# Two attention layers: scales computed first, weight rounding later, value copies behind the sums, power tables cast behind the pooling matrices

## The edit

- The query scales and biases and the key biases get a buffer for each layer. Layer 0's are computed right behind the pooling, layer 1's in the first step of layer 0.
- The centring of the context weights and the block scales of the feed-forward weights move from ahead of layer 0 into its first step; the rounding of the feed-forward weights moves to the start of the context stage.
- VectorE copies a chunk's values at the end of odd steps, behind the sums, and not at the end of even ones. TensorE makes the values of chunks 2 and 3 in steps 2 and 4, behind the mix, and not in steps 1 and 3.
- GpSimd casts and splits the power tables after the pooling matrices are finished.
- In layer 1 GpSimd clears the value buffer as soon as the feed-forward's last operands are made, and VectorE builds the one-hot table of the next stage after the first scores. One wait is added ahead of layer 1's second scores.

```diff
-        qscale, qbias, kbias = cols(G), cols(G), cols(HG)
+        qscales, qbiases, kbiases = ([cols(G) for _ in range(2)] for _ in range(3))
...
+            pool.wait_ge(a["mats"], 4)
             pool.tensor_copy(powers[:, 0:LAGS * TW], POW).then_inc(a["powers"], 1)
...
-        def ffn_weights_dve(dve):
+        def ffn_weight_steps_dve(dve):
             dve.wait_ge(l_ffn, 16)
             wb = t_ffn[:, :].rearrange("p (n b) -> p n b", b=QB)
             link(dve.tensor_reduce(wscale, wb, AX.X, ALU.max, apply_absolute_value=True))
             link(dve.tensor_scalar(wscale, wscale, 1.0 / 7.0, 1e-12, ALU.mult, ALU.max))
             link(dve.reciprocal(winv, wscale))
+
+        def ffn_weight_rounding_dve(dve):
+            wb = t_ffn[:, :].rearrange("p (n b) -> p n b", b=QB)
             link(dve.tensor_tensor(wb, wb, over(winv, 2, QB), ALU.mult))
             link(dve.tensor_scalar(t_ffn[:, :], t_ffn[:, :], MAGIC, MAGIC + 7.0, ALU.add, ALU.min))
             link(dve.tensor_scalar(t_ffn[:, :], t_ffn[:, :], MAGIC - 8.0, MAGIC, ALU.max, ALU.subtract))
             dve.tensor_tensor(wb, wb, over(wscale, 2, QB), ALU.mult).then_inc(ff["w"], 1)
...
             def scores(j):                      # attention_pe
+                if i == 1 and j == 1:
+                    pe.wait_ge(l1["h"], CH)
...
                 if 2 <= j <= PARTS + 1:
                     mix(j - 2)
-                if j % 2 and j + 3 < PARTS:
-                    values((j + 3) // 2)
+                if j in (2, 4):
+                    values(j // 2 + 1)
...
             if i == 1:                          # attention_pool
-                pool.wait_ge(l1["tok"], CH + 1)
+                pool.wait_ge(ff["o"], CH)
                 pool.memset(V_ALL, 0.0).then_inc(s["zeroed"], 1)
...
+        def attention_scales_dve(dve, i):
+            dve.wait_ge((l_attn0, l_attn1)[i], 16)
+            note(dve.tensor_scalar(kbiases[i], K["hmask"], AW[i]["bk"], None, ALU.mult))
+            link(dve.tensor_scalar(qscales[i], K["gmask"], 1.0 / float(np.sqrt(HD)), None, ALU.mult))
+            dve.tensor_scalar(qbiases[i], qscales[i], AW[i]["bq"], None, ALU.mult).then_inc(at["scales"], 1)
+
         def attention_dve(dve, i):
             s, past, w = at, passed[i], AW[i]
-            dve.wait_ge((l_attn0, l_attn1)[i], 16)
-            scale = 1.0 / float(np.sqrt(HD))
-            note(dve.tensor_scalar(kbias, K["hmask"], w["bk"], None, ALU.mult))
-            link(dve.tensor_scalar(qscale, K["gmask"], scale, None, ALU.mult))
-            dve.tensor_scalar(qbias, qscale, w["bq"], None, ALU.mult).then_inc(s["scales"], 1)
-            if i == 1:
-                hot_dve(dve, l2, IN["category"])
+            if i == 0:
+                attention_scales_dve(dve, 0)
...
                     scores(j)
+                if j == 0 and i == 0:
+                    attention_scales_dve(dve, 1)
+                    ctx_weights_dve(dve)
+                    ffn_weight_steps_dve(dve)
+                if j == 0 and i == 1:
+                    hot_dve(dve, l2, IN["category"])
                 if 1 <= j <= PARTS:
                     sums(j - 1)
...
-                if j % 2 == 0 and j + 2 < PARTS:
+                if j % 2 == 1 and j + 1 < PARTS:
                     move_v(dve, i, j // 2 + 1, 1, s["v_dve"])
...
+            ffn_weight_rounding_dve(dve)        # ctx_dve
             split(0)
...
             pooling_dve(dve)
-            ctx_weights_dve(dve)
-            ffn_weights_dve(dve)
             attention_dve(dve, 0)
```

More of the change, by code:

```diff
@@ L443, in expand @@
                 for g in range(G):
-                    act.activation(qv(Q2[j % 2])[:, :, g, :], q, ACT.Identity, bias=qbias[:, g:g + 1],
-                                   scale=qscale[:, g:g + 1])
+                    act.activation(qv(Q2[j % 2])[:, :, g, :], q, ACT.Identity, bias=qbiases[i][:, g:g + 1],
+                                   scale=qscales[i][:, g:g + 1])
                 k = bank(j % 2)[:, PT:2 * PT].rearrange("p (b s) -> p b s", b=PB)
                 for h in range(HG):
-                    ins = act.activation(qv(K2[j % 2])[:, :, h, :], k, ACT.Identity, bias=kbias[:, h:h + 1],
+                    ins = act.activation(qv(K2[j % 2])[:, :, h, :], k, ACT.Identity, bias=kbiases[i][:, h:h + 1],
                                          scale=K["hmask"][:, h:h + 1])
```

## The program it belongs to

```python
x = x + attn0(pooled(x))        # pooling: masked softmax over the 32 tokens of a sequence, one matrix per sequence
x = x + ffn(ctx(x))             # ctx: causal moving averages; ffn: 4-bit weights, 16-bit activations
x = x + attn1(own_linear(x))    # a weight matrix per sequence, chosen by an id
x = x + moe(own_linear2(x))     # again a matrix per sequence, then two rounds of experts

# attention (16 heads of 8 features; layer 0 has a window, layer 1 a bias by distance)
q, k, v = x @ wq.T + bq, x @ wk.T + bk, x @ wv.T + bv
attn = softmax(mask(q @ k.T / sqrt(8)))
out = (attn @ v) @ wo.T + bo

# weights of the ffn, blocks of 32
s  = max(max(abs(w)) / 7, 1e-12)
wq = clip(round(w / s), -8, 7) * s
```

## The kernel as it stood

| | us |
|---|---|
| median of 3 runs | 579.68 (577.4 to 579.96) |
| profiled execution, its own time | 575.81 |
| span of the profiled execution | 574.0 |
| TensorE matmul busy in the span | 433.6 (76%) |
| VectorE busy | 414.9 (72%) |
| ScalarE busy | 245.7 (43%) |
| GpSimd busy | 169.3 (29%) |

### One profiled run, no edit

The page is one execution under the profiler, slowest core; times in us unless marked ns, Lnnn a source line. Parts: engine busy times, 40 slices in busy tenths (PEclk is TensorE's granted clock), DMA queues, the critical chain, the costliest instruction groups (busy, mean ns, idle before and its releaser), DMA issues. The chain is left out here.

```text
span 574.0 us, 9774 instructions
## 1 busy us (share of the span) xinstructions
PE 433.6 (76%) x3438; PEld 336.7 (59%) x3438; DVE 414.9 (72%) x776; ACT 245.7 (43%) x410; POOL 169.3 (29%) x134
## 2 busy tenths in 40 slices
PE   2457586499698759505487768579999999999993
PEld 0144475467576644204235557458788887887882
DVE  6693899938816466597736499866778779779775
ACT  1119587262021334894603979422422224224220
POOL 6921344504818610000303155534021121111011
PEclk9858878789759879955589879778999999999998
DMA  8200000000000001111111122210000000000000
GB/s 319 102 0 2 1 1 2 1 2 1 2 0 1 1 28 45 47 42 45 46 41 34 56 61 62 57 34 1 1 1 1 1 2 0 1 21 1 18 20 18
DMA packets 20635, 16.05 MB, mean 28 GB/s; under 512 B 2288, under 2 KB 19056, under 8 KB 20208
## 3 DMA queue, kind: packets, MB, share of 16 engines
q1 hardware_dynamic: 20592, 15.48, 8.4%
HBM read 14.42 MB, written 1.05 MB: 27 GB/s over the span
## 5 line engine op out<-in xcount | busy, mean ns | idle before, releaser
L1431 ACT ACTIVATE arena<-PS,small 128x512 f32<-128x512 f32 x64 | 44.0, 688 | 117.1 <-PE PS L1356 117.0
L1371 PE MATMUL PS<-t_moe,arena 128*128 128x128 f32 x512 | 70.0, 280 | 1.6 <-DVE arena L1539 1.5
L1371 PEld LDWEIGHTS PS<-t_moe,arena 128*128 128x128 f32 x512 | 65.3, 193 | 8.4 <-DVE arena L1539 4.5
L1539 DVE SCALAR_TENSOR_TENSOR arena<-PS,t_moe,arena 128x512 f32<-128x512 f32 x64 | 48.0, 750 | 26.2 <-issue 19.1
L391 PE MATMUL PS<-arena 128*128 128x128 f32 x256 | 40.5, 324 | 22.3 <-ACT arena L448 22.3
L1559 DVE SCALAR_TENSOR_TENSOR arena<-PS,arena 128x128 f32<-128x128 f32 x192 | 53.6, 341 | 3.8 <-PE PS L1371 3.7
L1354 PE MATMUL PS<-mod_high,powers 128*128 128x512 f32 x128 | 56.0, 438 | 0.0
L495 POOL TENSOR_TENSOR arena<-arena,small 128x1024 f32<-128x1024 f32 x16 | 30.6, 1914 | 83.1 <-DVE small L526 48.5
L391 PEld LDWEIGHTS PS<-arena 128*128 128x128 f32 x256 | 39.3, 237 | 26.0 <-ACT arena L448 25.1
L1356 PE MATMUL PS<-mod_high,powers 128*128 128x512 f32 x128 | 50.8, 397 | 0.0
L1355 PE MATMUL PS<-mod_low,powers 128*128 128x512 f32 x128 | 50.3, 393 | 0.0
(11 more groups left out here) (286 smaller groups left out, 971.4 us busy)
## 6 DMA issues: line engine op xcount, KB each, us to landing
chosen<-w_subject SPq DMA_DIRECT2D x64, 64.0 KB, 1.7
chosen<-w_category SPq DMA_DIRECT2D x64, 64.0 KB, 1.8
t_moe<-moe_w SPq DMA_DIRECT2D x1, 1625.5 KB, 13.3
X<-x_fm SPq DMA_DIRECT2D x1, 1024.0 KB, 6.6
chosen<-x_tm SPq DMA_DIRECT2D x1, 1024.0 KB, 8.6
out<-arena SPq DMA_DIRECT2D x4, 256.0 KB, 2.3
t_attn<-attn SPq DMA_DIRECT2D x2, 321.5 KB, 9.4
t_ffn<-ffn_w SPq DMA_DIRECT2D x1, 576.0 KB, 10.6
```

The costliest lines, as they stand in the source:

```text
L1371: ins = pe.matmul(to[:, t * P:(t + 1) * P], HH[u % 3][:, t * P:(t + 1) * P], w, start=k >= 2 or (k == 0 and t == 0), stop=k >= 2, skip_gro ...
L1431: act.activation(SB[u % 3], bank(2 + u % 2), ACT.Silu, bias=gbias[:, k:k + 1]).then_inc(mo["s"], 1)
L1539: dve.scalar_tensor_tensor(HH[u % 3], bank(u % 2), bias, SB[u % 3], ALU.add, ALU.mult).then_inc(mo["hh"], 1)
```

## Measured

New time over old: 0.9856, so faster.

| | before | after |
|---|---|---|
| median of 14 runs each, us | 579.99 (574.64 to 586.37) | 575.63 (564.97 to 580.15) |
| ratio, without the longest runs | | 0.9856, 95% interval 0.9815 to 0.9898 |
| profiled execution: time / span, us | 575.81 / 574.0 | 576.61 / 574.8 |

The runs of each kernel spread over 12 to 15 us, and the ratio leaves out those over 1.5% above the fastest of the same kernel (4 of 14 before, 9 of 14 after), so it shows more than the medians do (0.9925). The profiled execution of the changed kernel is longer than its median, so the two traces are not compared as wholes but stage by stage.

A forecast was written before the change was run, and what follows sets the result against it. It took VectorE, nearly back to back after each attention layer's bad opening, as the bound, with weight loads behind layer 1 capping gains. 7.5 + 3.5 = 11 us off 579.7 us gave 569 us, range 564 to 575 us.

The forecast's parts named there:

- The opening gains 4.0 us because a small product stops waiting for GpSimd: Pooling: with the cast behind the matrices it ends some 3.6 us earlier; scales ahead of the weights give another 0.4 us.
- Filling VectorE's 8.28 us gap is worth 3.5 us of layer 0: Layer 0: moved scale and weight work fills VectorE's idle 8.28 us, about 1.5 us stays idle, 3.5 us gained.
- its way to the other side: Both layers: later value matmuls delay ScalarE some 2.3 us per chunk; slow TensorE clock eats the gain: 583 us; slower 0.02.
- The rounding costs nothing ahead of the context stage: Context stage's start: 4.2 us of weight rounding fits into the 6.12 us that VectorE waits there.
- Layer 1 starts 4 us sooner, gains 3 us by order, and 3.5 us of that count: Layer 1: earlier scales and clearing plus reordering give 7 us; the next stage's weight loads let 3.5 us count.
- the transfers' start doesn't move against layer 1: Weight loads for the stage behind layer 1: their start stays fixed against it, so at most 3.6 us counts.
- Everything behind layer 0 keeps its length: Stages behind layer 0: the forecast's sum holds no term for them except layer 1's 3.5 us.

The follow-up runs named there:

- half the last loads: The changed kernel with only 32 of the 64 weight matrices loaded for the stage behind layer 1; 573.23 us against 576.78 us before the change, ratio 0.9878.

## Review

### Why the prediction was right in direction, and which step of it failed

What made the kernel faster is the earlier start and the earlier end of layer 0, and nothing in layer 1. Only the scales first, the weight steps later and the cast behind the matrices, with all else as before, took the kernel from 579.5 to 571.4 us (ratio 0.9897); with the new order of copies in layer 0 as well, and layer 1 as before, it took 566.95 us against 576.78 us (0.9813). The whole change took 575.6 us against 580.0 us by medians, at a ratio on record of 0.9856.

The forecast was 569 us, 564 to 575, by a sum of 11 us: 4.0 at the opening, 3.5 in the rest of layer 0, 3.5 in layer 1. Applied to the median before, the ratio gives 571.6 us; the plain median, 575.63 us, lies just above the range. That the total came so near owes something to luck: one term of it gave nothing, while layer 0 can give more than its 7.5 us. With layer 1 as before, layer 0's last residual came 9.8 us earlier, 1.3 us of them because eight matmuls early in the pooling, which the change doesn't touch, took 4.85 us and not 6.13 us.

- *The opening gains 4.0 us because a small product stops waiting for GpSimd.* Right in mechanism and size: the product fell from 3.04 to 0.17 us, an operation ahead of it from 1.57 to 0.69 us, and the first expansion moved from 43.29 to 38.89 us. What wasn't said is that the parts need each other. With only the cast moved the matrices came 3.7 us earlier and the first expansion 0.8 us later, since the scales then stood behind weight work that GpSimd's cast and subtraction blocked.
- *Filling VectorE's 8.28 us gap is worth 3.5 us of layer 0.* The mechanism held, the size went with TensorE's clock. From the first expansion to the last residual the layer took 76.9 us before, 76.0 us in two traces of the changed kernel, 74.4 us with half the last loads (the same instructions up to there), 73.0 us with layer 1 put back, and 71.3 us with nothing but the copies changed. In the changed kernel's own trace, then, the term was 0.9 us and not 3.5. There the values of chunk 2, now behind the mix, took 2.07 and 2.08 us at a granted clock of 0.50, and the next residual waited 1.41 us for an output behind them; with layer 1 put back the same matmuls ran at 1.00 (2.4 GHz), took 1.12 and 1.16 us, and that wait was gone. The forecast had named the later value matmuls and a slow clock as its way to the other side. It had ScalarE wait for them, which it did (1.58 us), and its exponential came 2.6 us after its operands were ready; but VectorE got to that exponential only later and without a wait. What VectorE did wait for was the output projection, which the forecast didn't name.
- *The rounding costs nothing ahead of the context stage.* Right: 2.3 of 6.1 us stayed idle.
- *Layer 1 starts 4 us sooner, gains 3 us by order, and 3.5 us of that count.* This step failed. The attention did get 5.2 us shorter (from 74.0 to 68.8 us between the last token output and its last residual), and nothing arrived: in the changed kernel TensorE waited 3.76 us for the weight loads, and its next 64 matmuls took 3.64 us instead of 1.95 us. The room was put at the 3.6 us between the end of the last row of the loads (379.24 us) and the old start (382.91 us). But such a row is the issue of a load and not its transfer. The last load's row and its line in the profile's list of transfers (its last number is the time from issue to landing, in us), before and then after the change:

```profile
378.89 0.34 SPq L1693 DMA_DIRECT2D chosen<-w_category  x1
chosen<-w_category SPq DMA_DIRECT2D x1, 64.0 KB, 2.3
```

```profile
381.09 0.34 SPq L1704 DMA_DIRECT2D chosen<-w_category  x1
chosen<-w_category SPq DMA_DIRECT2D x1, 64.0 KB, 1.8
```

So the last weights landed at about 381.2 us before, and the room was 1.7 us. In the changed kernel they landed at about 382.9 us, and TensorE started at 382.95 us. That the transfers' start doesn't move against layer 1 was right; but layer 1 itself began later. The loads are issued behind the token stage, which lasted 9.9 us instead of 8.6 us, so they began 1.4 us later, and their issue took 72.3 us instead of 71.5 us. The later landing used up the whole room. With half of the loads the wait was gone and the stretch from the last token output to the first expert matmul fell from 81.2 to 74.8 us: the loads set the start. With layer 1 put back the kernel was no slower (ratio 0.9813).
- *Everything behind layer 0 keeps its length.* Not so in the traces of the changed kernel. The context stage, the same instructions, took 77.4 to 77.6 us in six kernels and 82.5 us in both traces of the changed one. The window over the stage in the changed kernel, and below it in the same kernel with half of the last loads, where nothing differs up to there (span of the window, its length, busy time of TensorE, its weight loads, VectorE, ScalarE and GpSimd, each with its number of instructions, then TensorE's granted clock and two figures on the transfers):

```profile
121.44:203.98 82.54, 70.50 (x360) 53.80 (x358) 46.74 (x60) 19.69 (x30) 39.97 (x32) 0.77 0.00 1
```

```profile
120.14:197.78 77.64, 65.91 (x360) 50.10 (x358) 46.68 (x60) 19.71 (x30) 40.01 (x32) 0.82 0.00 1
```

Only the busy time of TensorE and its weight loads differs, with the granted clock (0.77 against 0.82). These 5 us eat the gain of layer 0 in the profiled execution. Why isn't settled: nothing that runs up to there differs between these two kernels. But it doesn't look like chance alone. The mean granted clock of the whole execution was 0.825 to 0.845 in 24 of the changed kernel's 26 runs, 0.832 to 0.854 in the four with half of the last loads, and 0.851 to 0.864 in the four with layer 1 put back (these two on the same chip). Up to the context stage the last of these differs from the changed kernel only by three small scale operations of layer 1, which the change puts into layer 0's first step. Whether these or something else of layer 1's part lower the clock no run shows.

### What to carry to other kernels

Work won ahead of a load is worth only what lies between the moment the load lands and its reader's old start. Take the landing from the profile's list of transfers, not from the end of the load's row, which is its issue, and look at what starts the load. When an operation of GpSimd moves, look up what VectorE does beside its new place, and move the things that are urgent ahead of it: here one line alone gave nothing, and with the scales ahead of the weights it gave all. Where TensorE alternates between waiting and short work, read the granted clock of each stage, since a longer wait can come with slower matmuls behind it.

### What the runs showed of the hardware

- A VectorE operation on 128x4 elements that takes 0.23 us took 4.65 us beside GpSimd's subtraction and ended within 0.03 us of it; the one-hot table took 6.23 us instead of 1.29 us beside the 5.22 us clearing. A reduction that takes 1.34 us alone took 1.34 us beside the subtraction too. The Trainium skill, "SBUF — State Buffer", section "Who interferes with whom", says that the two engines share a pair of ports, which `tensor_scalar` among others can use, that whoever issues first holds it for its whole instruction while the other blocks, and that on trn2 a reduction never contends. The traces agree, with the numbers of this paragraph: the clearing began 0.07 us ahead of the table operation that it blocked. In the first case they don't show who was first: the subtraction's row begins 0.02 us behind that of the operation it held up.
- A wait that was a little longer went with a loss greater than itself. In front of the token stage TensorE waited 2.7 to 2.9 us for its loads in the five kernels with the late clearing, and its first four transposes took 0.66 us; it waited 3.1 to 3.4 us in the three traces with the early one, the transposes took 1.12 us at a granted clock of 0.50, and the stage 1.2 us more. Whether the clearing made the wait longer isn't shown; in the changed kernel the last load was issued 0.1 us later than before, and TensorE had finished its earlier work 0.2 us sooner.
